# Attention and int8 feed-forward block: tile transposes as DMAs, the int8 product read by ScalarE, late inputs placed in SyncE's order

## The chip, the core and the metric

One core of a Trainium2 chip runs the whole program. The metric is the device time of one execution in microseconds (us). PE is TensorE (PEld its weight load), DVE is VectorE, ACT is ScalarE, POOL is GpSimd, SP is SyncE, and SPq is the queue on which SP issues DMAs.

## The reference

The input is x of 4 x 512 tokens with 256 features. The block is attention, a residual and a layernorm, then a quantized linear layer, a residual and a layernorm:

```python
q, k, v = x@Wq + bq, x@Wk + bk, x@Wv + bv      # 16 query heads, 4 key/value heads, 16 wide
q, k = rope(q), rope(k)
p = softmax(causal(q @ k.T / 4)); x = layernorm(x + (p @ v) @ Wo)
s = max(absmax(x), 1e-7) / 127; qx = clip(round(x / s), -128, 127)      # per token
out = (qx @ weight.T) * s * w_scale + bias     # weight int8, out as float16
x = layernorm(x + out)
```

## The kernel before

The 2048 tokens are 16 tiles of 128 (four for each of the four sequences). Each engine runs a list of steps, written out by hand in `ORDER`; engines meet through semaphores alone, so a step that waits holds up everything behind it on its engine. A step is a letter and a number. For tiles 0 to 15:

- **P, p**: PE projects a tile into queries, keys and values; ACT copies it from PSUM to `qkv` (L493). **R**: POOL (tiles 0 and 1: DVE) applies the rotation and writes `roped`, which has two slots (u % 2): R of tile u waits until T of tile u-2 has read its slot.
- **T, t**: PE turns `roped` by eight 128x128 transposes into `side_ps` (L771); ACT copies that bank to `qkA` (L497, 128x1024). `qkA` holds the turned queries and keys.
- **F, X, K**: PE computes the scores of 32 query tokens for the row maximum ("fronts", L790 and L791, 176 units F0 to F175; tile 15 has the last sixteen, F160 to F175), DVE reduces them (L606, 137 reduces), and POOL splits the maximum into two bf16 numbers (L440).
- **G, f, g**: PE turns the maxima, ACT copies them to `peakT` (L501), and SP writes them as rows of `qkA` with two DMAs (L370). The first score of a tile waits for its g.
- **k**: SP copies the keys of a tile into `kD` with four DMAs (L363), once t of the tile is done. The score of a tile with its own keys waits for it.
- **S, E, W**: PE makes scores (160 units, L727 and L730), ACT takes the exponential (L487), PE weighs the values (L748) into `mix_ps`. **n, r, N**: ACT copies `mix_ps` to `mixs` (L518), DVE takes the reciprocal of the sums, POOL multiplies into `att` (L435).

The rest works on nine groups of one or two tiles (`DENSE`): **U, u, M** turn `att` and multiply by Wo; **s, m, a** are the first layernorm (DVE statistics, POOL moments, ACT the scaling L512, for the last three groups DVE L632); **B, Q, q** quantize; **D, d** turn the integers; **L** is the int8 product on PE (L829), **l** reads it from PSUM on DVE with both scales (L675) into `fo`; **H** adds bias and residual (POOL L464 and L466, for the last three groups DVE); **Z, z, Y** are the second layernorm; **O** stores. `FAST` names the last three groups.

SP issues everything it issues in one queue: five DMAs for x, biases and the first of three `kD` fills, then two more fills of 512 KB, Wo, the int8 weights, two scale and bias tiles and all of x again for the residual (1 MB, L352), and only then the steps k, g and O. Its order begins `k0 g0 k1 k2 g1 g2 g3 g4 k3`. All dense inputs raise one semaphore, `dense_in`; the residual x raises one, `xres_in`.

Of the kernel before, what the change touches and what calls it, by code (L numbers as in the profile page):

```python
# [7 lines left out]
TOK = 128  # L8
# [27 lines left out]
PROB_RING = 8  # L36
DENSE = [(0, 1,), (2, 3,), (4, 5,), (6, 7,), (8, 9,), (10, 11,), (12, 13,), (14,), (15,)]
# [4 lines left out]
LINEAR_ACT = False  # L42
# [3 lines left out]
FOLD = True  # L46
OWN_RING = 3
# [20 lines left out]
def reduces():  # L68

    out, k = [], 0  # L70
    while k < len(FRONTS):
# [18 lines left out]
        P0 P1 P2 T0 P3 T1 F0 F1 F2 F3 F4 F5 T2 F6 F7 F8 F9 P4 F10 F11 G0 F12 P5 F13 F14 F15 T3 F16 F17 S0 F18 T4 F19 F20 S1 W0  # L90
        F21 F22 G1 F23 S2 P6 F24 F25 S3 W1 F26 T5 W2 W3 F27 F28 F29 S4 S5 F30 P7 F31 S6 F32 F33 S7 G2 F34 W4 S8 F35 S9 W5 T6
        W6 F36 F37 W7 W8 S10 S11 F38 T7 S12 F39 W9 F40 F41 S13 S14 W10 W11 F42 P8 F43 F44 S15 S16 F45 P9 F46 S17 F47 F48 P10
        F49 W12 W13 S18 S19 F50 W14 G3 W15 F51 S20 F52 F53 S21 W16 W17 S22 U0 F54 S23 F55 F56 M0 S24 F57 S25 W18 F58 G4 W19
        S26 W20 F59 S27 W21 W22 W23 S28 F60 F61 S29 F62 T8 W24 S30 F63 F64 F65 W25 W26 S31 G5 F66 W27 W28 S32 W29 F67 F68 S33
        F69 S34 F70 P11 F71 S35 F72 S36 W30 F73 S37 F74 S38 W31 W32 S39 W33 W34 S40 W35 F75 F76 F77 W36 S41 W37 W38 S42 F78 G6
        S43 W39 F79 S44 F80 F81 S45 W40 W41 F82 S46 T9 W42 D0 S47 F83 F84 S48 W43 F85 L0 S49 T10 W44 F86 S50 W45 S51 W46 F87
        W47 W48 U1 F88 S52 F89 W49 S53 F90 F91 W50 W51 S54 F92 S55 T11 F93 F94 F95 S56 M1 G7 S57 W52 W53 F96 W54 S58 F97 S59
        F98 W55 S60 W56 F99 S61 W57 W58 F100 F101 S62 W59 W60 F102 P12 F103 S63 F104 S64 W61 W62 G8 U2 F105 F106 W63 S65 P13
        F107 S66 S67 F108 F109 M2 S68 W64 W65 S69 G9 F110 W66 S70 F111 W67 S71 F112 F113 S72 F114 S73 P14 F115 S74 F116 S75
        F117 P15 W68 F118 S76 W69 W70 S77 D1 F119 S78 W71 F120 F121 W72 S79 S80 F122 T12 W73 S81 W74 W75 L1 F123 S82 T13 W76  # L100
        F124 S83 W77 F125 W78 W79 S84 F126 T14 W80 S85 F127 F128 W81 W82 S86 F129 F130 W83 G10 S87 D2 F131 S88 T15 S89 F132
        W84 F133 W85 S90 F134 S91 F135 W86 F136 L2 S92 G11 F137 S93 W87 W88 S94 F138 W89 S95 U3 S96 W90 W91 F139 S97 F140 M3
        S98 F141 S99 W92 W93 F142 S100 F143 W94 S101 W95 W96 W97 S102 W98 F144 G12 S103 S104 W99 F145 W100 F146 W101 S105 S106
        F147 U4 F148 F149 W102 W103 S107 F150 S108 M4 S109 W104 W105 W106 W107 S110 F151 F152 S111 W108 W109 F153 S112 F154
        W110 S113 F155 S114 F156 F157 F158 S115 G13 W111 D3 S116 F159 W112 W113 S117 F160 S118 L3 S119 F161 W114 S120 W115
# [24 lines left out]
        X135 X136 B5 s6 Z3 q5 a6 N14 d5 B6 l5 q6 s7 Z4 a7 B7 d6 q7 l6 Z5 N15 H6 s8 Z6 a8 B8 d7 q8 l7 H7 d8 Z7 l8 H8 Z8 Y6 Y7  # L130
        Y8
# [62 lines left out]
def build(nc, x, xT, wqkv_in, bqkv_in, Wo, wT, w_scale, bias, table, out, own=None):  # L194
# [5 lines left out]
    with ctx:  # L200
# [42 lines left out]
        rden = sb("rden", [128, 2, HEADS], fp32)  # L243
# [19 lines left out]
        mixs = sb("mixs", [128, 2, HEADS * VA], fp32)  # L263
# [33 lines left out]
        x1_ok, x1v_ok, amax_ok, qsc_ok, qrec_ok = sems("x1_ok", "x1v_ok", "amax_ok", "qsc_ok", "qrec_ok")  # L297
        ratio_ok, ratiov_ok, q8_ok = sems("ratio_ok", "ratiov_ok", "q8_ok")
# [37 lines left out]
        def _(sp):  # L336
# [4 lines left out]
            for n in range(OWN_RING if FOLD else 0):  # L341
                sp.dma_start(kD[:, n, :, :, :].rearrange("p g t c -> p (g t c)"), own).then_inc(own_in[n], 16)
                if n == 0:
                    sp.dma_start(xt[:, :, SEQ:], xT[:, :, SEQ:]).then_inc(xt_in[2], 16)
            if not FOLD:
                sp.dma_start(xt[:, :, SEQ:], xT[:, :, SEQ:]).then_inc(xt_in[2], 16)
            sp.dma_start(wo[:, :, :], Wo.rearrange("(c p) d -> p c d", p=128)).then_inc(wo_in, 16)
            sp.dma_start(w8[:, :, :], wT.rearrange("(c p) d -> p c d", p=128)).then_inc(dense_in, 16)
            sp.dma_start(wsc[:, :], w_scale.rearrange("d a -> a d").broadcast_to([128, HID])).then_inc(dense_in, 16)
            for m in range(2):  # L350
                sp.dma_start(bfc[:, m, :], bias.rearrange("(a d) -> a d", a=1).broadcast_to([128, HID])).then_inc(dense_in, 16)
            sp.dma_start(xres[:, :, :], x.rearrange("(s p) d -> p s d", p=128)).then_inc(xres_in, 16)  # L352
# [29 lines left out]
        def _(pool):  # L382
# [21 lines left out]
            for kind, u in steps("gpsimd"):  # L404
                if kind == "R":
# [19 lines left out]
                    if u >= 2:  # L425
                        pool.wait_ge(side_full, side_at("T", u - 2) + 1)
# [113 lines left out]
        def _(dve):  # L540
# [25 lines left out]
            for kind, u in steps("vector"):  # L566
# [299 lines left out]
```

## Time and profile before

| | us |
|---|---|
| median of 2 runs | 162.98 (162.59 to 163.37) |
| profiled execution | 163.0 |
| its span, first to last instruction | 161.1 |
| outside the span | 1.9 |

The time within the span is read from the busy time of each engine, first whole and then in stretches of 10 us; then from the chain of work that ended last, from the cost of one instruction of each kind (groups by line), and from the issues on SP's queue in order of time. Busy TensorE time is modelled and can overlap, so a full stretch is not TensorE at its peak.

### The profile page before, as it was taken

To read this page: it belongs to the slowest core of one execution; us is meant where nothing else is said; L and a number is where in the kernel's file an instruction comes from. 1 tells how busy PE (TensorE), PEld (TensorE's weight loads), DVE (VectorE), ACT (ScalarE), POOL (GpSimd) and SP (SyncE) were. 2 spreads that over 40 slices of the span, in tenths; PEclk is the share of its full clock that TensorE was granted. 3 is DMA by queue.
4 is the path that set the end of the run, shared out by engine and by line. 5 is a ranking of instruction groups with operands and counts; after the bars stand their busy time and mean duration, and the time that the engine had idled before them with its cause. 6 is when DMAs were issued, how large, how long until landed. Compare 5 with 4: busy or idle time off the path is not lost.

```text
span 161.1 us, 4893 instructions
## 1 busy us (share of the span) xinstructions
PE 137.2 (85%) x1699; PEld 90.3 (56%) x1704; DVE 136.6 (85%) x335; ACT 124.1 (77%) x244; POOL 92.8 (58%) x204
## 2 busy tenths in 40 slices
PE   6698859899999999799999999999999797893310
PEld 6154446474776667567657867667677455471000
DVE  3419958798889999799999999999999799899893
ACT  3236458799899989699999999999999798992000
POOL 1056754722469743075269996984947904093892
PEclk9999999999999999999999999999999999999555
DMA  4896501000000111000010000102001101000035
GB/s 154 300 383 169 176 18 22 6 2 0 7 3 18 21 25 21 14 0 2 10 27 12 16 7 18 22 8 77 4 21 22 65 4 67 0 6 0 0 130 195
DMA packets 11017, 8.28 MB, mean 51 GB/s; under 512 B 6385, under 2 KB 9842, under 8 KB 10994
## 3 DMA queue, kind: packets, MB, share of 16 engines
q1 hardware_dynamic: 10706, 7.54, 15.6%
q10 hardware_dynamic: 288, 0.43, 0.8%
q8 instruction: 14, 0.23, 0.6%
q14 instruction: 9, 0.07, 0.2%
HBM read 4.69 MB, written 2.10 MB: 42 GB/s over the span
## 4 chain that ended last, share of the span: by engine, by line
PE 61%; DVE 12%; SPq 8%; DMA 6%; ACT 6%; issue 4%; POOLq 0%; POOL 0%; ACTq 0%; DVEq 0%
PE front_ps L790 15%; PE score_ps L730 11%; PE score_ps L727 7%; PE mix_ps L748 7%; SPq L363 7%; DMA qkA<-peakT 4%; PE side_ps L771 4%; ACT qkA L497 3%; PE side_ps L756 2%; DMA xt<-in_xT 2%; PE front_ps L791 2%; DVE stat L560 2%; ACT prob L487 2%; PE dense_ps L829 2%; PE dense_ps L814 2%
## 5 line engine op out<-in xcount | busy, mean ns | idle before, releaser
L606 DVE TENSOR_REDUCE nmax<-front_ps 128x1 f32<-128x320 f32 (+21 forms) x137 | 88.3, 677 | 12.8 <-PE front_ps L791 11.1
L487 ACT ACTIVATE prob<-score_ps 128x512 bf16<-128x512 f32 x160 | 89.2, 601 | 9.1 <-PE score_ps L730 4.7
L790 PE MATMUL front_ps<-qkA 128*128 128x384 bf16 (+9 forms) x171 | 51.7, 332 | 1.2 <-DVE nmax L606 0.8
L730 PE MATMUL score_ps<-qkA 128*128 128x512 bf16 x96 | 35.3, 380 | 3.5 <-DMA qkA<-peakT 2.6
L791 PE MATMUL front_ps<-tab 128*128 128x32 bf16 (+2 forms) x176 | 32.4, 186 | 0.4
L748 PE MATMUL mix_ps<-qkv,prob 128*128 128x17 bf16 x640 | 31.9, 171 | 0.6 <-ACT prob L487 0.4
L748 PEld LDWEIGHTS mix_ps<-qkv,prob 128*128 128x128 bf16 x640 | 26.7, 96 | 7.1 <-ACT prob L487 1.0
L727 PE MATMUL score_ps<-qkA,kD 128*128 128x128 bf16 x256 | 24.2, 219 | 2.1 <-DMA qkA<-peakT 1.7
L790 PEld LDWEIGHTS front_ps<-qkA 128*128 128x128 bf16 x176 | 17.1, 97 | 10.9 <-issue 5.4
L416 POOL TENSOR_TENSOR rot<-qkv,tab 128x320 bf16<-128x320 bf16 x14 | 10.4, 744 | 15.7 <-ACT qkv L493 15.7
L497 ACT ACTIVATE qkA<-side_ps 128x1024 bf16<-128x1024 bf16 x16 | 16.5, 1034 | 3.5 <-PE side_ps L771 3.4
L791 PEld LDWEIGHTS front_ps<-tab 128*128 128x128 bf16 x176 | 17.2, 98 | 3.6
L727 PEld LDWEIGHTS score_ps<-qkA,kD 128*128 128x128 bf16 x256 | 15.0, 97 | 6.1 <-DMA qkA<-peakT 1.9
L730 PEld LDWEIGHTS score_ps<-qkA 128*128 128x128 bf16 x96 | 8.9, 96 | 10.0 <-ACT prob L487 6.2
L435 POOL TENSOR_TENSOR att<-mixs,rden 128x256 bf16<-128x256 f32 x13 | 8.1, 624 | 10.2 <-DVE rden L614 10.2
L398 POOL TENSOR_TENSOR rstd<-vare,mhalf 128x2 f32<-128x2 f32 (+1 forms) x18 | 12.1, 671 | 0.6
L420 POOL TENSOR_TENSOR rot<-qkv,tab 128x160 bf16<-128x160 bf16 x28 | 12.1, 454 | 0.0
L394 POOL TENSOR_TENSOR vare<-mom,epsc 128x2 f32<-128x2 f32 (+1 forms) x18 | 3.6, 197 | 14.2 <-DVE mom L564 14.1
L771 PE MATMUL side_ps<-tab,roped 128*128 128x128 bf16 x128 | 10.6, 230 | 0.0
L493 ACT ACTIVATE qkv<-side_ps 128x384 bf16<-128x384 f32 x13 | 6.4, 492 | 5.0 <-PE side_ps L759 5.0
L440 POOL TENSOR_TENSOR nmax<-nmax 128x16 bf16<-128x16 f32 x16 | 3.5, 218 | 10.5 <-DVE nmax L606 10.5
L430 POOL TENSOR_TENSOR roped<-rot 128x256 bf16<-128x256 bf16 x14 | 9.3, 666 | 0.0
(73 smaller groups left out, 189.6 us busy)
## 6 DMA issues: line engine op xcount, KB each, us to landing
out<-fo SPq DMA_DIRECT2D x7, 256.0 KB, 2.2
kD<-in_own SPq DMA_DIRECT2D x3, 512.0 KB, 7.6
kD<-qkA SPq DMA_DIRECT2D x64, 16.0 KB, 1.9
xt<-in_xT SPq DMA_DIRECT2D x1, 768.0 KB, 6.9
qkA<-peakT SPq DMA_DIRECT2D x32, 4.0 KB
xt<-in_xT SPq DMA_DIRECT2D x2, 128.0 KB, 4.3
bfc<-in_bias SPq DMA_DIRECT2D x2, 128.0 KB, 8.4
out<-fo SPq DMA_DIRECT2D x2, 128.0 KB, 2.1
```

What stands on the lines that cost most here:

```text
L363: sp.dma_start(kD[rows, u % OWN_RING, g, :, :], qkA[rows, n, GH + g, TOK * i:TOK * (i + 1)].unsqueeze(1).broadcast_to([DH, SUBS, TOK]))\
L398: pool.tensor_tensor(root[:, part], var_eps[:, part], mhalf[:, two], ALU.pow).then_inc(rooted, len(ms))
L420: pool.tensor_tensor(r2[:, :, :, to], a[:, :, :, of], sinr[:, i:i + 1, to].unsqueeze(1).broadcast_to([128, GROUPS, GH + 1, DH // 2]), ALU. ...
L487: act.activation(prob[:, u % PROB_RING, :].rearrange("p (h t c) -> p t h c", h=GH, c=SUB), score_ps[u % SCORE_RING][:, :].rearrange("p (t ...
L497: act.activation(qkA[:, u // TILES, :, TOK * (u % TILES):TOK * (u % TILES + 1)], side_half.rearrange("p (b c) -> p b c", c=TOK), ACT.Copy) ...
L606: dve.tensor_reduce(to, src, AX.X, ALU.max, negate=True).then_inc(max_ok, 1)
L727: mm = pe.matmul(score_ps[u % SCORE_RING][:, TOK * t:TOK * (t + 1)], kD[:, tile % OWN_RING, g, t, :], qkA[:, n, t, TOK * i:TOK * (i + 1)], ...
L730: mm = pe.matmul(score_ps[u % SCORE_RING][:, :].rearrange("p (t c) -> p t c", c=TOK), qkA[:, n, GH + g, TOK * j:TOK * (j + 1)], qkA[:, n, ...
L748: mm = pe.matmul(mixed[:, GH * g + h, :], pr[:, h, :], qkv[:, tile - tile % TILES + j, g, VAT:VAT + VA], start=(j == 0 and g == 0 and h == ...
L771: mm = pe.transpose(to, roped[:, u % 2, e * TOK:(e + 1) * TOK], ident)
L790: pe.matmul(bank, queries, qkA[:, n, GH + g:GH + g + fit, 0:wide], start=True, stop=False)
L791: mm = pe.matmul(bank[:, :, wide - SUB:wide], sel, tri.unsqueeze(1).broadcast_to([128, fit, SUB]), start=False, stop=True)
```

## The change

Seven things are edited.

1. `DMA_TURNS`: tiles 4 to 15 are no longer turned by PE and copied by ACT. SP gets a step T for each: five `dma_start_transpose` from `roped` into `qkA`, one for the keys (128 x 512) and four for the queries (32 x 512 each). T and t of these tiles leave the orders of PE and ACT. F, k and the next R in the slot now wait for all five to land.
2. `LINEAR_ACT = True`: for the first six groups ACT reads the int8 product out of PSUM (L675 on DVE becomes an ACTIVATE of 128x256 per tile, scaled by the token's scale), DVE makes a float copy of that scale (`qscf`, 128x2), and POOL multiplies by the weight scales (one TENSOR_TENSOR of 128x512 float32 per group) ahead of H's two operations.
3. `SUMS_RING = 4`: `mixs` and `rden` have four slots, not two.
4. The two later `kD` fills, the int8 weights, Wo, scales and bias, and the residual x (now four DMAs, one for each sequence) become steps C0 to C7 of SP's order.
5. `dense_in` is split (`w8_in` for the weights), `xres_in` is four semaphores.
6. All orders are written anew. P of the last sequence comes much earlier on PE (P12 after F61, before it was after F102).
7. `POOL_AMAX` is a switch that is off.

```diff
-LINEAR_ACT = False
+LINEAR_ACT = True
+SUMS_RING = 4
+DMA_TURNS = (4, 5, 6, 7, 8, 9, 10, 11, 12, 13, 14, 15, )
+POOL_AMAX = False
     "tensor": """
-        P0 P1 P2 T0 P3 T1 F0 F1 F2 F3 F4 F5 T2 F6 F7 F8 F9 P4 F10 F11 G0 F12 P5 F13 F14 F15 T3 F16 F17 S0 F18 T4 F19 F20 S1 W0
+        P0 P1 T0 P2 F0 T1 F1 F2 F3 P3 F4 F5 F6 F7 T2 F8 F9 F10 F11 P4 F12 G0 F13 F14 F15 P5 F16 F17 T3 F18 F19 S0 F20 F21 G1
...
     "scalar": """
-        p0 p1 p2 t0 t1 p3 t2 p4 f0 p5 t3 E0 t4 E1 f1 E2 p6 E3 t5 E4 E5 p7 n0 E6 E7 f2 E8 E9 t6 E10 E11 E12 t7 E13 E14 p8 E15
+        p0 p1 t0 p2 t1 p3 t2 p4 f0 p5 t3 f1 E0 E1 p6 E2 E3 E4 p7 n0 E5 E6 p8 f2 E7 E8 p9 E9 E10 E11 p10 E12 n1 E13 p11 E14 E15
...
     "gpsimd": """
-        R2 R3 K0 R4 K1 R5 R6 K2 w0 R7 N0 K3 K4 N1 R8 K5 m0 R9 R10 K6 N2 Q0 R11 N3 K7 N4 H0 K8 m1 K9 N5 Q1 m2 R12 R13 K10 R14
-        Q2 R15 N6 H1 K11 K12 N7 z0 N8 H2 m3 N9 Y0 z1 Q3 K13 m4 z2 Y1 N10 Y2 Q4 K14 N11 H3 H4 m5 N12 K15 Q5 m6 m7 H5 z3 z4 m8
-        z5 z6 Y3 Y4 z7 Y5 z8
+        R2 R3 K0 K1 R4 R5 K2 R6 N0 N1 K3 R7 K4 R8 m0 K5 R9 w0 Q0 K6 N2 R10 N3 R11 K7 K8 N4 H0 N5 m1 R12 K9 z0 Q1 m2 Y0 N6 Q2
+        K10 R13 R14 H1 N7 K11 R15 N8 K12 m3 N9 Q3 m4 H2 K13 Q4 z1 N10 K14 Y1 N11 z2 Y2 m5 N12 H3 K15 Q5 m6 H4 H5 m7 z3 Y3 z4
+        m8 z5 z6 Y4 z7 Y5 z8
     """,
     "sync": """
-        k0 g0 k1 k2 g1 g2 g3 g4 k3 k4 g5 k5 k6 k7 g6 g7 g8 k8 k9 g9 k10 g10 k11 k12 g11 k13 O0 g12 g13 k14 k15 O1 g14 g15 O2
-        O3 O4 O5 O6 O7 O8
+        C0 C1 k0 k1 k2 g0 C2 g1 C3 T4 C4 g2 T5 T6 k3 g3 T7 T8 k4 g4 g5 k5 T9 g6 k6 T10 C5 g7 T11 k7 k8 g8 g9 T12 k9 g10 T13
+        k10 C6 T14 g11 C7 k11 k12 T15 g12 g13 k13 g14 k14 O0 k15 g15 O1 O2 O3 O4 O5 O6 O7 O8
     """,
+        def wait_turned(eng, u):
+            if u in DMA_TURNS:
+                eng.wait_ge(turned_in[u % 2], 16 * (SUBS + 1) * sum(v % 2 == u % 2 for v in DMA_TURNS if v <= u))
+            else:
+                eng.wait_ge(side_free, side_at("T", u) + 1)
...
+                elif kind == "T":
+                    n, i = u // TILES, u % TILES
+                    sp.wait_ge(roped_set, 6 if FOLD else 4)
+                    wait_roped(sp, u)
+                    sp.dma_start_transpose(out=qkA[:, n, GH:, TOK * i:TOK * (i + 1)], in_=roped[:, u % 2, GH * TOK:BLOCKS * TOK])\
+                        .then_inc(turned_in[u % 2], 16)
+                    for t in range(SUBS):
+                        sp.dma_start_transpose(out=qkA[:, n, t, TOK * i:TOK * (i + 1)].rearrange("p (h c) -> p h c", c=SUB),
+                                               in_=roped[SUB * t:SUB * (t + 1), u % 2, 0:GH * TOK])\
+                            .then_inc(turned_in[u % 2], 16)
...
                 elif kind == "F":
-                    pe.wait_ge(side_free, side_at("T", tile) + 1)
+                    wait_turned(pe, tile)
```

The step C2 issues two DMAs (int8 weights, Wo), C3 three (scales, bias twice), each other C one. The branch `LINEAR_ACT` was in the kernel before: on POOL `fo = fo * wsc` ahead of `f16 = fo + bias`, on ACT one `activation(fo, dense_ps, Copy, scale=qscf)` for each tile.

## Rows read from the trace of the kernel before

**Rows 1.** The page, its head, busy time and granted clock.

```profile
span 161.1 us, 4893 instructions
PE 137.2 (85%) x1699; PEld 90.3 (56%) x1704; DVE 136.6 (85%) x335; ACT 124.1 (77%) x244; POOL 92.8 (58%) x204
PEclk9999999999999999999999999999999999999555
```

**Rows 2.** Busy time by stretch: PE, PEld, DVE, ACT, POOL, clock, DMA share, GB/s.

```profile
20.00:30.00 10.00, 7.63 (x87) 4.74 (x86) 7.10 (x12) 6.55 (x11) 5.61 (x12) 1.00 0.08 16
100.00:110.00 10.00, 9.61 (x133) 6.51 (x131) 9.50 (x30) 9.76 (x21) 8.27 (x19) 1.00 0.08 17
110.00:120.00 10.00, 9.72 (x146) 7.14 (x145) 9.57 (x25) 9.91 (x23) 7.13 (x19) 1.00 0.11 34
150.00:161.10 11.10, 2.00 (x8) 0.53 (x8) 7.66 (x24) 0.00 (x0) 7.37 (x16) 0.50 0.34 118
```

**Rows 3.** The chain that ended last, in time: start, us, what (beginning, and one later T).

```profile
8.94 0.98 PE side_ps L771 x8
9.94 1.03 ACT qkA L497
12.59 0.32 PE front_ps L790
20.38 1.64 DMA qkA<-peakT
96.08 0.45 PE side_ps L771 x8
```

**Rows 4.** Instructions by line: busy us, mean ns of one, idle before.

```profile
L606 DVE TENSOR_REDUCE nmax<-front_ps 128x1 f32<-128x320 f32 (+21 forms) x137 | 88.3, 677 | 12.8 <-PE front_ps L791 11.1
L497 ACT ACTIVATE qkA<-side_ps 128x1024 bf16<-128x1024 bf16 x16 | 16.5, 1034 | 3.5 <-PE side_ps L771 3.4
L675 DVE SCALAR_TENSOR_TENSOR fo<-dense_ps,qsc,wsc 128x256 f32<-128x256 f32 x16 | 7.1, 476 | 0.8 <-PE dense_ps L829 0.6
L512 ACT ACTIVATE x<-dense_ps,shift,rstd 128x256 bf16<-128x256 f32 x12 | 6.1, 562 | 0.0
L518 ACT ACTIVATE mixs<-mix_ps 128x272 f32<-128x272 f32 x13 | 5.3, 406 | 0.0
L464 POOL TENSOR_TENSOR f<-fo,bfc 128x512 f16<-128x512 f32 x6 | 7.6, 1272 | 0.8 <-DVE fo L675 0.8
L649 DVE RECIPROCAL qrec<-qsc 128x2 f32<-128x2 bf16 (+1 forms) x9 | 1.5, 166 | 0.8
```

**Rows 5.** SP's queue in time: start, us, issues of one kind, start to end.

```profile
1.50 0.48 SPq L339 DMA_DIRECT2D bqkv<-in_bqkv_in  x1
7.02 0.95 SPq L351 DMA_DIRECT2D bfc<-in_bias  x2
8.20 0.77 SPq L352 DMA_DIRECT2D xres<-in_x  x1
10.99 8.66 SPq L363 DMA_DIRECT2D kD<-qkA  x4
21.05 5.19 SPq L363 DMA_DIRECT2D kD<-qkA  x8
26.28 1.20 SPq L370 DMA_DIRECT2D qkA<-peakT  x2
```

**Rows 6.** The key copies' issue (L363) and DMA issues with us to landing.

```profile
L363 SPq DMA_DIRECT2D kD<-qkA x64: 585/596/5752, 11.0 to 123.1; - x64
out<-fo SPq DMA_DIRECT2D x7, 256.0 KB, 2.2
```

**Rows 7.** PE in time: the front F160, the first of tile 15.

```profile
116.18 0.34 PE L790 MATMUL front_ps<-qkA 128*128 128x416 bf16 x1
116.36 0.18 PE L791 MATMUL front_ps<-tab 128*128 128x32 bf16 x1
```

**Rows 8.** POOL in time, late: H5's two operations and the m steps before and after.

```profile
140.84 0.19 POOL L394 TENSOR_TENSOR vare<-mom,epsc 128x1 f32<-128x1 f32 x1 [6.00 <-DVE mom L564]
141.63 1.27 POOL L464 TENSOR_TENSOR f<-fo,bfc 128x512 f16<-128x512 f32 x1
143.05 1.15 POOL L466 TENSOR_TENSOR h<-f,x 128x512 f32<-128x512 f16 x1
```

More of the change, by code:

```diff
@@ L94 @@
[L94 to L105, printed above, removed]
@@ new lines @@
+        F142 F143 W97 S103 W98 W99 F144 S104 U4 W100 W101 S105 F145 W102 W103 S106 F146 M4 S107 S108 F147 F148 W104 S109 F149
+        S110 F150 G12 S111 F151 S112 W105 W106 F152 F153 S113 F154 W107 D3 W108 W109 S114 W110 F155 S115 F156 F157 S116 W111
+        W112 W113 S117 L3 W114 W115 F158 S118 W116 S119 F159 G13 F160 F161 S120 W117 W118 D4 W119 S121 F162 S122 F163 L4 F164
+        F165 S123 S124 W120 W121 U5 F166 S125 W122 F167 W123 S126 G14 M5 S127 W124 F168 W125 S128 W126 F169 S129 W127 F170
@@ L262, in build @@
         qscf = sb("qscf", [128, ALL], fp32)
-        mixs = sb("mixs", [128, 2, HEADS * VA], fp32)
+        mixs = sb("mixs", [128, SUMS_RING, HEADS * VA], fp32)
         qrec = sb("qrec", [128, ALL], fp32)
@@ L283, in sems @@
             return [sem(name) for name in names]
-        table_in, weights_in, bias_in, wo_in, dense_in, xres_in = sems(
-            "table_in", "weights_in", "bias_in", "wo_in", "dense_in", "xres_in")
+        table_in, weights_in, bias_in, wo_in, w8_in, dense_in = sems(
+            "table_in", "weights_in", "bias_in", "wo_in", "w8_in", "dense_in")
+        xres_in = sems(*[f"xres_in{n}" for n in range(BATCH)])
         xt_in = [sem(f"xt_in{n}") for n in range(3)]
@@ L340, in _ @@
             sp.dma_start(xt[:, :, 2 * TOK:SEQ], xT[:, :, 2 * TOK:SEQ]).then_inc(xt_in[1], 16)
[L341 to L352, printed above, removed]
+            if FOLD:
+                sp.dma_start(kD[:, 0, :, :, :].rearrange("p g t c -> p (g t c)"), own).then_inc(own_in[0], 16)
+            sp.dma_start(xt[:, :, SEQ:], xT[:, :, SEQ:]).then_inc(xt_in[2], 16)
             for kind, u in steps("sync"):
@@ L371, in _ @@
                                      peakT[a::2, u, :]).then_inc(peak_in[i], 16)
+                elif kind == "C":
+                    if u < 2:
+                        if FOLD:
+                            sp.dma_start(kD[:, u + 1, :, :, :].rearrange("p g t c -> p (g t c)"), own).then_inc(own_in[u + 1], 16)
+                    elif u == 2:
+                        sp.dma_start(w8[:, :, :], wT.rearrange("(c p) d -> p c d", p=128)).then_inc(w8_in, 16)
+                        sp.dma_start(wo[:, :, :], Wo.rearrange("(c p) d -> p c d", p=128)).then_inc(wo_in, 16)
+                    elif u == 3:
+                        sp.dma_start(wsc[:, :], w_scale.rearrange("d a -> a d").broadcast_to([128, HID])).then_inc(dense_in, 16)
+                        for m in range(2):
+                            sp.dma_start(bfc[:, m, :], bias.rearrange("(a d) -> a d", a=1).broadcast_to([128, HID]))\
+                                .then_inc(dense_in, 16)
+                    else:
+                        n = u - 4
+                        sp.dma_start(xres[:, TILES * n:TILES * (n + 1), :],
+                                     x[SEQ * n:SEQ * (n + 1), :].rearrange("(s p) d -> p s d", p=128)).then_inc(xres_in[n], 16)
                 elif kind == "O":
@@ L446, in _ @@
                     moments(u, mom, vare, nmean, rstd, shift, mom_ok, pre_ok, rstd_ok, shift_ok)
+                elif kind == "A":
+                    ms, part, done = tiles_of(u)
+                    pool.wait_ge(dense_free, dense_at("M", u) + 1)
+                    pool.wait_ge(x1_ok, u + 1)
+                    pool.tensor_reduce(amax[:, part], x1[:, part, :], AX.X, ALU.max,
+                                       apply_absolute_value=True).then_inc(amaxp_ok, len(ms))
+                    pool.wait_ge(amaxp_ok, done)
+                    pool.tensor_scalar(qsc[:, part], amax[:, part], Q_EPS, 1.0 / 127.0, ALU.max, ALU.mult).then_inc(qscp_ok, len(ms))
                 elif kind == "Q":
@@ L516, in _ @@
                     act.wait_ge(weighed, LAST_SCORE[u] + 1)
-                    need(act, att_ok, u - 1)
-                    act.activation(mixs[:, u % 2, :], mix_ps[:, 0:HEADS * VA], ACT.Copy).then_inc(mixed_ok, 1)
+                    need(act, att_ok, u + 1 - SUMS_RING)
+                    act.activation(mixs[:, u % SUMS_RING, :], mix_ps[:, 0:HEADS * VA], ACT.Copy).then_inc(mixed_ok, 1)
                 elif kind == "d":
@@ L613, in _ @@
                     dve.wait_ge(mixed_ok, u + 1)
-                    dve.reciprocal(rden[:, u % 2, :], mixs[:, u % 2, :].rearrange("p (h c) -> p h c", c=VA)[:, :, DH])\
+                    dve.reciprocal(rden[:, u % SUMS_RING, :], mixs[:, u % SUMS_RING, :].rearrange("p (h c) -> p h c", c=VA)[:, :, DH])\
                         .then_inc(den_ok, 1)
@@ L636, in _ @@
                     ms, part, done = tiles_of(u)
-                    dve.wait_ge(dense_free, dense_at("M", u) + 1)
-                    if len(ms) == 2 and u not in FAST:
-                        dve.wait_ge(x1_ok, u + 1)
-                    if len(ms) == 2 and u in FAST:
-                        dve.wait_ge(x1v_ok, u + 1 - FAST[0])
-                    dve.tensor_reduce(amax[:, part], x1[:, part, :], AX.X, ALU.max,
-                                      apply_absolute_value=True).then_inc(amax_ok, len(ms))
-                    dve.wait_ge(amax_ok, done)
-                    dve.tensor_scalar(qsc[:, part], amax[:, part], Q_EPS, 1.0 / 127.0, ALU.max, ALU.mult).then_inc(qsc_ok, len(ms))
-                    dve.wait_ge(qsc_ok, done)
+                    if POOL_AMAX and u not in FAST:
+                        dve.wait_ge(qscp_ok, done)
+                    else:
+                        before = slow_tiles if POOL_AMAX else 0
+                        dve.wait_ge(dense_free, dense_at("M", u) + 1)
+                        if len(ms) == 2 and u not in FAST:
+                            dve.wait_ge(x1_ok, u + 1)
+                        if len(ms) == 2 and u in FAST:
+                            dve.wait_ge(x1v_ok, u + 1 - FAST[0])
+                        dve.tensor_reduce(amax[:, part], x1[:, part, :], AX.X, ALU.max,
+                                          apply_absolute_value=True).then_inc(amax_ok, len(ms))
+                        dve.wait_ge(amax_ok, done - before)
+                        dve.tensor_scalar(qsc[:, part], amax[:, part], Q_EPS, 1.0 / 127.0, ALU.max, ALU.mult)\
+                            .then_inc(qsc_ok, len(ms))
+                        dve.wait_ge(qsc_ok, done - before)
                     if LINEAR_ACT and u not in FAST:
```

98 lines of the change are left out of this document (58 added, 40 removed).

## The prediction

> **What bounds the kernel now.** I read the page's head first, then the stretches. No engine is the bound alone: PE and DVE are each busy 85% of the span, ACT 77% [rows 1]. The stretches show where that average comes from. Between 30 and 130 us three engines are full together: from 100 to 120 us PE has 9.6 and 9.7 of 10 us, DVE 9.5 and 9.6, ACT 9.8 and 9.9 [rows 2]. Ahead of that all three have room (20 to 30 us: 7.6, 7.1, 6.6), and in the last 11 us PE has 2.0 and ACT nothing, while DVE and POOL work through the last layernorm [rows 2]. So relief on one engine alone is worth little in the middle; relief on all three at once is worth about the smallest of the three. The start is a chain of single steps: T0 on PE at 8.94, t0 on ACT, the first front on the chain at 12.59, and the first maxima landed at 22.0 (20.38 + 1.64) [rows 3]. SP's queue is what the change loads most. It now issues 96 DMAs of kinds k and g at about 0.6 us each (8 in 5.19 us, 2 in 1.20 us [rows 5]), about 58 us in a span of 161, so it is mostly free.
>
> **PE.** Twelve groups of eight transposes go. One group takes 0.45 us [rows 3]: 12 x 0.45 = 5.4 us off PE.
>
> **ACT.** Twelve copies of 1.034 us go, 12.4 us. Twelve reads of the int8 product come. The nearest rows are L512 (same shape, scaled, 0.562) and L518 (plain copy, 0.406) [rows 4]; I take 0.55, 6.6 us. Net 5.8 us off, bounds 5.7 to 7.5.
>
> **DVE.** Twelve L675 of 0.476 go, 5.7 us. Six 128x2 copies come, priced as the reciprocal on the same shape, 0.166 [rows 4], 1.0 us. Net 4.7 us off.
>
> **POOL.** Six multiplies of 128x512 come, priced as L464, 1.272 each [rows 4]: 7.6 us more, from 92.8 [rows 1] to 100.4 of 161. It has room on average, but between 100 and 110 us it is busy 8.3 of 10 [rows 2]. The place that could matter is the end: H5 grows from 1.27 + 1.15 to 3.7 us and now stands ahead of m7, where m7 was ahead of it before [rows 8]. Behind m7 waits a7 on DVE. Against that, L5 stands two scores earlier in the order, and DVE loses one pair of L675 there. I cost the end at nothing; without that cover it costs up to the 1.3 us of the new multiply plus the 1.2 of being overtaken, 2.5.
>
> **The middle.** All three full engines are relieved: 5.4, 5.8, 4.7. I take 4.5 us for the time, the smallest less the part that falls outside the full stretch. Bounds: 0 (the relief lands beside waits) and 5.8.
>
> **The start.** T0 no longer stands behind P2 on PE, and F0 no longer behind T1 and P3's place. T1 and a projection are each about 1 us there (T0 0.98 [rows 3]). I take 2.0 us, bounds 0 and 4. The first k0 DMAs took 8.66 us to issue where four later ones take 2.6, the first one 5.75 us [rows 5, 6], behind 1 MB of residual x and the other loads. Those now come after g1. This frees SP in the start, but g0 now stands behind k1 and k2 (5.2 us), so S0 gains about 1.5 us, inside the 2.0.
>
> **The semaphores, rings and splits.** The four slots of `mixs` and split input semaphores only take waits away; none of these waits shows among what I read, so nothing, cover or not.
>
> **The price of T on SP, on which all hangs.** The trace holds no transposing DMA. A plain issue costs 0.48 (one row of biases) to 0.77 us (all of x), 0.596 for the key copies [rows 5, 6]. From above I have only the 5.75 us of the blocked issue. I take 0.70, between the usual one and the longest that was not blocked, since a transpose is a more complex instruction: T = 5 x 0.70 = 3.5 us. Landing: as a 256 KB store, 2.2 us [rows 6], a tile being 256 KB.
>
> Now the sum along SP's new order. T4 stands behind g1 and C3. g1 was issued at 26.28 [rows 5]; 2.0 us earlier, plus 1.2 and 1.5 for C3, T4 starts at 27.0. From T4 to T15 SP must issue ten k steps (10 x 2.6), ten g (10 x 1.2), C4 to C7 (4 x 0.6) and twelve T: 40.4 + 12 T. Tile 15 has landed at 27.0 + 40.4 + 12 T + 2.2 = 69.6 + 12 T. Its first front, F160, ran at 116.4 [rows 7]; with 2.0 us from the start and 3.8 of the 4.5 gained by then it is due at 110.5 or so. So SP keeps up if T is at most 3.4 us, 0.68 an issue. Beyond that everything from F160 on is late: that is 161.1 - 116.4 = 44.7 us, less the remaining 0.7, plus the 1.9 outside the span. **Time = 69.6 + 12 T + 44.0 + 1.9 = 115.5 + 12 T**, when that is more than what the engines need. Two other places are as tight: g3, without slack before, now follows T5, T6 and k3. And R14 and R15 on POOL wait until T12 and T13 have landed (before: until PE had read the slot), with H1, N7, K11 and K12 queued behind them, and g11 and g12 behind those. At T = 3.5 both hide, as the tiles land ahead of their R; a late T delays them as well, which is in the line above and not added.
>
> **The sum.** 163.0 (this execution, the same as the median of 162.98) - 2.0 - 4.5 = 156.5 by the engines. SP's line gives 115.5 + 42 = 157.5 at T = 3.5. I forecast 157.5: SP just becomes the pace.
>
> The rows show a plain issue of 0.596 us and no transposing one [rows 6]. The Trainium skill, page "VectorE: DVE Perf Modes", section "The three transpose paths", puts a 128x128 bf16 transpose at 1309 ns by DMA against 390 on TensorE. It doesn't say what part of that holds the issuing queue; if all of it did, and four times as much for the keys, an estimate by this page is T = 10.5 us and 241 us in all, where my sum has 157.5. The rule speaks against the change, and no run here shows it yet.
>
> **The rivals.**
>
> *SP falls behind (slower).* The issue grows with the data that it describes. The keys' transpose has four times the data of one of the queries'. If the queries' cost 0.59 and the keys' four times that, T = 2.36 + 2.36 = 4.7 us and the time is 115.5 + 56.6 = 172. Fronts of tiles 12 to 15 would wait for landed transposes, and g11 to g15 would stand late behind them. It decides from T = 4.0 on (0.80 an issue, 163.5, no gain left), and gives over 2% slower from 4.23 (166.3). For it: issues do get longer with what they describe, 0.48 to 0.77 [rows 5]. Against it: that is a factor of 1.6 over very different sizes. The skill's page on transpose paths, named above, is on this rival's side, and is why I give it more than the rows alone would.
>
> *The relief is hidden (no change).* PE's busy time is modelled, and DVE has 11.1 us of waits on fronts that need PE [rows 4]. If the middle gives nothing, the start 2.0 stays: 161.0. Or the middle gives its 4.5 and the end takes 2.5 and late g steps 2: 161.0 as well. For it: a list by hand gains only if every queue is in step. Against: three engines are full at once and all three lose work.
>
> *Transposes are as cheap as the smallest issue* (0.59, T = 3.0): SP's line is 151.5, the engines' 156.5 holds, perhaps 155 with the start's upper bound.
>
> **Chances.** Forecast and cheap transposes together 0.49 (155 to 159.7, T under 3.7), hidden relief or T between 3.7 and 4.2: 0.19 (within 2%), SP behind: 0.32. 2% is 3.3 us, about what a measurement of this kernel can tell from no change: faster is below 159.7, slower above 166.2. The range reaches from 155 (the engines' sum with a little more from the start) to 173 (T = 4.8), leaving out some 0.04 below and 0.15 above. The forecast case's own range is 155 to 159.7.
>
> **What the profile after would show.** SP's transposing issues at 0.70 us, 60 of them, and the queue nearly full from 27 to 110 us. PE without L771 beyond tile 3, and PE and ACT each 5 to 6 us less busy, DVE 4.7 less, POOL 7.6 more. The first front about 2 us earlier. F160 near 111. If fronts wait for DMA `qkA` from `roped` by more than a few us in all, SP or the landing is the pace and the forecast is low. If a transpose takes over 0.8 us of SP, or lands in much over 2.2 us, it is wrong on the slow side. If PE and DVE show the same idle time as before while less busy, the relief went into waits.

## The result and the profile after

| | before | after |
|---|---|---|
| median | 162.54 us (10 runs) | 198.34 us (11 runs) |
| ratio to before | | 1.215, interval 1.209 to 1.221 |
| profiled execution: time, span | 163.0, 161.1 | 199.1, 197.3 |

The change makes the kernel 22% slower; 157.5 was forecast, with a range to 173. The ratio leaves out the executions in the slower of the two states that this program shows from run to run; the two medians with all of them give 1.220. The page of the kernel after (span; busy time; share of the span in the chain that ended last, by engine and by line):

```profile
span 197.3 us, 4766 instructions
...
PE 142.1 (72%) x1604; PEld 90.4 (46%) x1608; DVE 136.3 (69%) x329; ACT 120.2 (61%) x244; POOL 100.1 (51%) x210
...
PEclk9879999699579966999579995899579999999855
...
SPq 51%; DVE 17%; PE 16%; issue 6%; DMA 5%; ACT 2%; POOL 1%; POOLq 0%; DVEq 0%; ACTq 0%
SPq L388 26%; SPq L378 11%; SPq L385 6%; SPq L395 6%; DVE nmax L658 4%; PE front_ps L844 4%; PE score_ps L787 3%; DVE stat L612 2%; DMA qkA<-roped 2%; DMA qkA<-peakT 2%; DMA xt<-in_xT 2%; DVE amax L698 1%; DVE x L684 1%; DVE q L718 1%; PE score_ps L784 1%
```

[rows 1] had three engines at 77 to 85% of 161 us; now none is over 72% of 197. Half of the chain is SPq, the time in which SP is issuing. L385 and L388 are the transposes of keys and queries, L378 the k step, L395 the g step. No engine does much more work than before; they wait. The waits (who, for whom: us, times, longest) show for what:

```profile
DVE nmax L658 <- PE front_ps L845: 45.9, 37, 6.1
ACT prob L539 <- PE score_ps L787: 22.5, 19, 5.2
...
POOL roped L470 <- DMA qkA<-roped: 17.8, 5, 6.1
...
PEld front_ps L844 <- DMA qkA<-roped: 10.8, 5, 4.4
PE score_ps L787 <- DMA qkA<-peakT: 10.6, 5, 3.7
```

DVE waits 45.9 us for fronts where it waited 11.1 [rows 4]. The fronts wait for turned tiles (`qkA` from `roped`), and the scores for the peaks that stand behind the transposes in the queue. SP's own queue, in time (start, us, what), shows it full: here the first tile T4, then one round, then T15 and the g steps that were late behind it.

```profile
22.00 1.09 SPq L395 DMA_DIRECT2D qkA<-peakT  x2
23.14 0.44 SPq L406 DMA_DIRECT2D wsc<-in_w_scale  x1
23.62 0.91 SPq L408 DMA_DIRECT2D bfc<-in_bias  x2
24.63 1.32 SPq L385 DMA_TRANSPOSE qkA<-roped  x1
26.00 6.54 SPq L388 DMA_TRANSPOSE qkA<-roped  x4
...
120.73 1.21 SPq L385 DMA_TRANSPOSE qkA<-roped  x1
121.98 5.08 SPq L388 DMA_TRANSPOSE qkA<-roped  x4
127.18 3.55 SPq L378 DMA_DIRECT2D kD<-qkA  x4
...
145.01 1.23 SPq L385 DMA_TRANSPOSE qkA<-roped  x1
146.28 5.81 SPq L388 DMA_TRANSPOSE qkA<-roped  x4
152.14 2.73 SPq L395 DMA_DIRECT2D qkA<-peakT  x4
```

And the transposes themselves (shortest, median, longest in ns): the queries' L388 with its time to landing, counted from the start of the issue, then the keys' L385:

```profile
L388 SPq DMA_TRANSPOSE qkA<-roped x48: 1228/1239/2697, 26.0 to 150.9; - x48
...
DMA to landing us min/median/max: 2.3/2.4/5.7
...
L385 SPq DMA_TRANSPOSE qkA<-roped x12: 1206/1222/1323, 24.6 to 145.0; - x12
```

The usual issue holds the queue 1.24 us, twice the 0.596 of a plain one [rows 6]. The sixty sum to 80.4 us, 1.34 each in the mean, since seven of them take about 2 us or more; with about 0.04 us between issues T is 6.9 us a tile, not 3.5.

### The profile page after: what moved, and what is told of

Read it like the earlier page. It is cut to its first block, busy times and chain, and to the rows that moved or that the text cites. A ratio compares the mean times of both kernels' runs of the same rounds, so it can differ in the third digit from the quotient of the medians.

```text
span 197.3 us, 4766 instructions
## 1 busy us (share of the span) xinstructions
PE 142.1 (72%) x1604; PEld 90.4 (46%) x1608; DVE 136.3 (69%) x329; ACT 120.2 (61%) x244; POOL 100.1 (51%) x210
## 4 chain that ended last, share of the span: by engine, by line
SPq 51%; DVE 17%; PE 16%; issue 6%; DMA 5%; ACT 2%; POOL 1%; POOLq 0%; DVEq 0%; ACTq 0%
SPq L388 26%; SPq L378 11%; SPq L385 6%; SPq L395 6%; DVE nmax L658 4%; PE front_ps L844 4%; PE score_ps L787 3%; DVE stat L612 2%; DMA qkA<-roped 2%; DMA qkA<-peakT 2%; DMA xt<-in_xT 2%; DVE amax L698 1%; DVE x L684 1%; DVE q L718 1%; PE score_ps L784 1%
## 5 line engine op out<-in xcount | busy, mean ns | idle before, releaser
L658 DVE TENSOR_REDUCE nmax<-front_ps 128x1 f32<-128x320 f32 (+21 forms) x137 | 89.3, 680 | 47.6 <-PE front_ps L845 45.9
L539 ACT ACTIVATE prob<-score_ps 128x512 bf16<-128x512 f32 x160 | 89.7, 597 | 43.8 <-PE score_ps L787 22.5
L844 PE MATMUL front_ps<-qkA 128*128 128x384 bf16 (+9 forms) x172 | 56.3, 357 | 12.6 <-DMA qkA<-roped 10.0
L787 PE MATMUL score_ps<-qkA 128*128 128x512 bf16 x96 | 38.7, 420 | 11.5 <-DMA qkA<-peakT 10.6
L784 PE MATMUL score_ps<-qkA,kD 128*128 128x128 bf16 x256 | 25.6, 228 | 13.6 <-DMA kD<-qkA 6.9
L845 PE MATMUL front_ps<-tab 128*128 128x32 bf16 (+2 forms) x176 | 33.9, 194 | 0.6 <-issue 0.5
L805 PE MATMUL mix_ps<-qkv,prob 128*128 128x17 bf16 x640 | 33.7, 172 | 0.0
L805 PEld LDWEIGHTS mix_ps<-qkv,prob 128*128 128x128 bf16 x640 | 28.7, 99 | 8.9 <-issue 2.0
L470 POOL TENSOR_TENSOR roped<-rot 128x64 bf16<-128x64 bf16 x14 | 4.3, 305 | 19.0 <-DMA qkA<-roped 17.8
L502 POOL TENSOR_SCALAR ratio<-x,qrec 128x256 bf16<-128x256 bf16 x12 | 5.6, 475 | 15.7 <-DVE qrec L706 15.7
L516 POOL TENSOR_TENSOR f<-fo,bfc 128x512 f16<-128x512 f32 x6 | 7.6, 1264 | 0.9
```

What stands on the lines that cost most here:

```text
L539: act.activation(prob[:, u % PROB_RING, :].rearrange("p (h t c) -> p t h c", h=GH, c=SUB), score_ps[u % SCORE_RING][:, :].rearrange("p (t ...
L658: dve.tensor_reduce(to, src, AX.X, ALU.max, negate=True).then_inc(max_ok, 1)
L784: mm = pe.matmul(score_ps[u % SCORE_RING][:, TOK * t:TOK * (t + 1)], kD[:, tile % OWN_RING, g, t, :], qkA[:, n, t, TOK * i:TOK * (i + 1)], ...
L787: mm = pe.matmul(score_ps[u % SCORE_RING][:, :].rearrange("p (t c) -> p t c", c=TOK), qkA[:, n, GH + g, TOK * j:TOK * (j + 1)], qkA[:, n, ...
L805: mm = pe.matmul(mixed[:, GH * g + h, :], pr[:, h, :], qkv[:, tile - tile % TILES + j, g, VAT:VAT + VA], start=(j == 0 and g == 0 and h == ...
L844: pe.matmul(bank, queries, qkA[:, n, GH + g:GH + g + fit, 0:wide], start=True, stop=False)
```

## The experiments

In all of them "before" is the kernel before on the same chip in the same job (164.0, 163.4 and 164.3 us in the three jobs).

**The price of an issue, by itself.** Behind the last store of the kernel before, nothing changed ahead of it:

```diff
+            for _ in range(3):
+                sp.dma_start_transpose(out=flat[:, 0:32], in_=roped[0:32, 0, 0:128]).then_inc(probe, 16)
+                n += 16
+                sp.wait_ge(probe, n)
...
```

> The kernel before, and behind its last store a row of DMAs on SyncE, each alone and waited for: three transposes each of 32x128, 32x512, 128x512 and 128x1024, then six of 32x512 with no wait between, then four plain copies of 128x1024. Theory A1, an issue costs by the transposing instruction, not by its data: all alone at 1.2 to 1.3 us, plain copies 0.6. Theory A2, the issue costs by data: 128x1024 takes eight times what 32x512 takes beyond a fixed part, and 32x128 is well under 1 us. The time is longer than before by the row itself, some 50 us.

The rows are, in order, 32x128, 32x512, 128x512 and 128x1024 alone, six of 32x512 in a row, and the plain copy of 128x1024, and the landing of the two of 128x1024:

```profile
L383 SPq DMA_TRANSPOSE kD<-roped x3: 1089/1095/1196, 160.5 to 165.1; - x3
L387 SPq DMA_TRANSPOSE kD<-roped x3: 1162/1163/1199, 167.3 to 172.0; - x3
L391 SPq DMA_TRANSPOSE kD<-roped x3: 1190/1191/1192, 174.3 to 179.2; - x3
L395 SPq DMA_TRANSPOSE kD<-roped x3: 1232/1232/1232, 181.6 to 187.8; - x3
...
DMA to landing us min/median/max: 3.0/3.1/3.1
...
L399 SPq DMA_TRANSPOSE kD<-roped x6: 1162/1239/1241, 190.9 to 197.2; - x6
...
L404 SPq DMA_DIRECT2D kD<-roped x4: 465/488/558, 199.6 to 206.6; - x4
...
DMA to landing us min/median/max: 2.3/2.3/2.4
```

Thirty-two times the data cost 1.23 us where the smallest cost 1.10. All are a little under what was expected (1.2 to 1.3, a plain one 0.6), but theory A1 holds and A2 falls: nearly all of the price is that of the instruction, and five small ones cost nearly five times one large one. Alone, one after the other, or amid the kernel makes little difference to the usual issue (1.16 to 1.24).

**One transposing DMA per tile.** The four issues for the queries are dropped and the fifth takes all of `roped`:

```diff
...
-                    sp.dma_start_transpose(out=qkA[:, n, GH:, TOK * i:TOK * (i + 1)], in_=roped[:, u % 2, GH * TOK:BLOCKS * TOK])\
+                    sp.dma_start_transpose(out=qkA[:, n, :, TOK * i:TOK * (i + 1)], in_=roped[:, u % 2, 0:BLOCKS * TOK])\
                         .then_inc(turned_in[u % 2], 16)
-                    for t in range(SUBS):
...
```

> The kernel after with one transposing DMA per tile (128 x 1024) where it has five; the queries of a tile then lie in another order in qkA, so the output is another, while every other instruction and order is as in the kernel after. Theory A, SyncE's queue is the pace through the number of transposing issues: one issue of about 1.3 us per tile gives 115.5 + 12 x 1.3 = 131 by the line of the prediction, so the engines set the time, 155 to 160 us, and SyncE has idle time again. Theory B, the time is lost to how transposes land or to what they do to other DMAs: the same data is moved, so above 180 us stay. Theory C, the new orders of the engines are at fault: also above 180.

157.7 us, ratio 0.961 (0.955 to 0.967): faster than before by 4%, with the same bytes turned by DMA, and with all orders of the kernel after. (Its queries lie in another order in `qkA`, so it does not compute the block; the work is the same.)

```profile
span 156.0 us, 4722 instructions
...
PE 133.5 (86%) x1608; PEld 85.7 (55%) x1608; DVE 134.2 (86%) x329; ACT 119.2 (76%) x244; POOL 100.3 (64%) x210
...
PE 56%; DVE 27%; DMA 5%; issue 5%; ACT 3%; POOL 2%; POOLq 0%; SPq 0%; DVEq 0%; ACTq 0%
```

SPq has gone from 51% of the chain to 0. Theories B and C both fall: the four further issues per tile are worth 40.6 us (198.3 less 157.7, in two jobs), more than the whole loss of 35.8.

**Two, three and four issues per tile.** The queries are cut into one, two or three DMAs, for instance:

```diff
-                    for t in range(SUBS):
-                        sp.dma_start_transpose(out=qkA[:, n, t, TOK * i:TOK * (i + 1)].rearrange("p (h c) -> p h c", c=SUB),
-                                               in_=roped[SUB * t:SUB * (t + 1), u % 2, 0:GH * TOK])\
+                    for lo, hi in ((0, 64), (64, 128)):
+                        sp.dma_start_transpose(out=qkA[:, n, 0:GH, TOK * i + lo:TOK * i + hi], in_=roped[lo:hi, u % 2, 0:GH * TOK])\
```

> The kernel after with two transposing DMAs per tile (keys 128x512, queries 128x512, the latter in another order, so another output). T = 2 x 1.27 = 2.5 us, SyncE's line 145.7: not binding, 156 to 160 us by theory A. If every issue costs its share of time, as a straight line from one (157.7) to five (198.3): 168 us.

> The kernel after with three transposing DMAs per tile (keys 128x512, queries 2 of 64x512, in another order, so another output). T = 3.8 us: by the line 115.5 + 12 x 3.8 = 161.1; 158 to 165 by theory A, where SyncE's queue begins to bind. By a straight line from one to five: 178 us.

> The kernel after with four transposing DMAs per tile (keys 128x512, queries 64x512 and 2 of 32x512, in another order, so another output). T = 5.1 to 5.4 us: by the line 177 to 180. By a straight line from one to five: 188 us.

| issues per tile | T, measured | line 115.5 + 12 T | time | ratio to before |
|---|---|---|---|---|
| 1 | 1.4 | 132 | 157.7 | 0.961 (0.955 to 0.967) |
| 2 | 2.8 | 149 | 156.5 | 0.954 (0.946 to 0.962) |
| 3 | 4.2 | 165 | 167.7 | 1.020 (1.009 to 1.030) |
| 4 | 5.4 | 181 | 183.1 | 1.119 (1.107 to 1.130) |
| 5 (after) | 6.9 | 198 | 198.3 | 1.215 (1.209 to 1.221) |

T is the sum of all transposing issues of the run over twelve, plus 0.04 us for each. This is a floor and a slope, not one straight line: up to two issues the engines set the time, and from three on each issue adds 15.4 and 15.2 us, which is 12 x 1.27. The sums that I gave for three and four (161 and 177 to 180) were 7 and 3 to 6 us low, and both ranges were missed. With the T that was measured the line is still 2 us low for both; the rest is that some issues take about 2 us (below), which I had not counted. The rival, a straight line from one issue to five, fails more clearly: it asked for 168, 178 and 188 us, and the runs gave 156.5, 167.7 and 183.1.

**Five plain DMAs in place of the five.** The prediction's own price on SP's queue:

```diff
-                    sp.dma_start_transpose(out=qkA[:, n, GH:, TOK * i:TOK * (i + 1)], in_=roped[:, u % 2, GH * TOK:BLOCKS * TOK])\
-                        .then_inc(turned_in[u % 2], 16)
+                    sp.wait_ge(peak_in[0], 32)
+                    sp.dma_start(qkA[:, n, GH:, TOK * i:TOK * (i + 1)], qkA[:, 0, GH:, 0:TOK]).then_inc(turned_in[u % 2], 16)
...
-                        sp.dma_start_transpose(out=qkA[:, n, t, TOK * i:TOK * (i + 1)].rearrange("p (h c) -> p h c", c=SUB),
+                        sp.dma_start(qkA[:, n, t, TOK * i:TOK * (i + 1)], qkA[:, 0, t, 0:TOK]).then_inc(turned_in[u % 2], 16)
```

> The kernel after with each of the five transposing DMAs of a tile replaced by a plain DMA of the same bytes that copies the turned tile 0 into the tile's place (so the output is another); orders, waits and the number of issues are as after. It prices an issue as the prediction did, about 0.6 us, T = 3.0. Theory A, the price of the transposing issue times its number is the whole loss: SyncE's line is 115.5 + 12 x 3.0 = 151.5, so the engines set the time, 155 to 160 us. Theory B, the number of DMAs on the queue or their waits is the loss, whatever each costs: above 180 us.

161.1 us, ratio 0.982 (0.974 to 0.991), 1.1 above the band given and 37 under the kernel after. The issues:

```profile
L386 SPq DMA_DIRECT2D qkA<-qkA x12: 619/675/1431, 24.0 to 108.5; - x12
...
L388 SPq DMA_DIRECT2D qkA<-qkA x48: 596/602/1244, 24.7 to 112.0; - x48
```

The number of DMAs and their waits are those of the kernel after, but for one wait more on the first maxima; the price is half, and the loss is gone. An issue took 0.66 us in the mean, so T, counted as in the table, is 3.5 us: just the price that the prediction took. At this price the change would have been nearly what it said, 161.1 against 157.5. The line gives 157.3; why it took 3.8 us more, and 3.4 more than with one issue, these runs do not show.

**The turns alone on the kernel before**, with its orders on the four other engines, its product on DVE and its inputs at the start; SP's order has the T steps where the kernel after has them:

```diff
 LINEAR_ACT = False
...
+DMA_TURNS = (4, 5, 6, 7, 8, 9, 10, 11, 12, 13, 14, 15, )
...
+        C0 C1 C2 C3 C4 C5 C6 C7 k0 g0 k1 k2 g1 T4 g2 T5 T6 k3 g3 T7 T8 k4 g4 g5 k5 T9 g6 k6 T10 g7 T11 k7 k8 g8 g9 T12 k9 g10
+        T13 k10 T14 g11 k11 k12 T15 g12 g13 k13 g14 k14 O0 k15 g15 O1 O2 O3 O4 O5 O6 O7 O8
```

> The kernel before with the DMA turns alone: T on SyncE for tiles 4 to 15 in the sequence that the kernel after has, all inputs issued at the start, product on DVE, two slots, the other engines' orders as before without T and t. Theory A: 190 to 205 us, the whole loss. Theory C: under 175, since the orders of PE, ACT, DVE and POOL are the old ones.

203.0 us, ratio 1.231 (1.216 to 1.245), as theory A expected: the turns alone bring the whole loss. What the other parts and the new orders win back is small: 1.231 against 1.215, with intervals that overlap.

**The product alone (with the four slots), and the kernel with one issue without it.** In both the place of l in the order is mine, behind the same fronts or scores as L on PE. The first of the two, against the kernel before:

```diff
+SUMS_RING = 4
...
-LINEAR_ACT = False
+LINEAR_ACT = True
...
+DMA_TURNS = ()
...
```

> The kernel before with the int8 product of the first six groups read by ACT and scaled on POOL, and four slots, alone; tiles are turned by PE and ACT as before. ACT is full from 30 to 130 us and gets 6.6 us more, DVE 4.7 less. If ACT is as much the bound as DVE: 164 to 168 us. If the relief of DVE decides: 158 to 161.

> The kernel with one transposing DMA per tile (queries in another order in qkA, so another output), with the int8 product of the first six groups back on DVE and one operation less on POOL. DVE gets 4.7 us more, ACT 6.6 less. If the smallest of three reliefs decides, as the prediction had it, DVE then has none and the time is 160 to 163 us against 157.7; if the relief of PE and ACT by the turns is what counts: 156 to 159.

168.6 us alone, ratio 1.036 (1.030 to 1.042): ACT was full and got more. Taken out of the kernel with one issue: 164.2 us, ratio 1.006 (1.001 to 1.011), against 0.961 with it. Both lie just above the ranges given for the rule "the smallest of the three reliefs decides" (164 to 168, 160 to 163) and far from the other ones. So the product through ACT loses 3.6% where ACT still copies all tiles and goes with a gain of 4.5% where twelve of its copies are gone. Neither part wins alone, which agrees with the rule in both directions; that my places for l have no part in it is not shown.

**The late inputs alone.**

```diff
-        k0 g0 k1 k2 g1 g2 g3 g4 k3 k4 g5 k5 k6 k7 g6 g7 g8 k8 k9 g9 k10 g10 k11 k12 g11 k13 O0 g12 g13 k14 k15 O1 g14 g15 O2
+        C0 C1 k0 g0 C2 k1 k2 g1 C3 g2 g3 C4 g4 k3 k4 g5 k5 k6 k7 g6 g7 C5 g8 k8 k9 g9 k10 C6 g10 k11 k12 g11 C7 k13 O0 g12 g13
...
```

> The kernel before with the late inputs as steps of SyncE's order alone (C0 C1 first, C2 after g0, C3 after g1, C4 after g3, C5 after g7, C6 after k10, C7 after g11), all other orders as before. If the first key copies were slow because of the residual x ahead of them, their 8.66 us of issue shrinks to about 3 and the first score comes 1 to 2 us earlier: 161 to 162.5 us. If that time is hidden behind the fronts: within 0.5 us of before.

163.6 us, ratio 1.007 (1.003 to 1.012), no gain. First SP's queue; then PE's first score of the second tile, in the kernel before and here, and a later wait of PE here; then the engines in one stretch (us, PE, PEld, DVE, ACT, POOL, clock, DMA share, GB/s):

```profile
8.89 2.67 SPq L380 DMA_DIRECT2D kD<-qkA  x4
14.83 1.25 SPq L397 DMA_DIRECT2D qkA<-peakT  x2
```

```profile
28.71 0.59 PE L730 MATMUL score_ps<-qkA 128*128 128x512 bf16 x2 [0.71 <-DMA qkA<-peakT]
...
26.02 1.01 PE L789 MATMUL score_ps<-qkA 128*128 128x512 bf16 x2 [2.42 <-DMA qkA<-peakT]
...
46.79 0.27 PE L869 MATMUL dense_ps<-xres,tab 128*128 128x256 bf16 x1 [1.85 <-DMA xres<-in_x]
```

```profile
25.00:30.00 5.00, 3.98 (x14) 1.40 (x15) 1.36 (x3) 2.44 (x5) 1.05 (x3) 0.53 0.31 67
```

The key copies do take 2.7 us where they took 8.66 [rows 5], and g0 is issued at 14.8, not 19.7. The start does gain: the first score runs at 17.4 us where it ran at 22.1, and the first one of the second tile 2.7 us sooner (26.02 against 28.71). Then the lead goes. PE had waited 2.4 us ahead of 26.02, and from 25 to 30 us its granted clock was 0.53, nearly all of it the lower of its two levels (1.2 of 2.4 GHz), where the kernel before had 1.00 [rows 2]. The same steps on PE up to the transposes of the seventh tile took 6.4 us where they had taken 3.7, with no idle time between them, and these transposes began at 32.45, as before (32.44). After that PE waited 1.85 us for the first quarter of the residual x, which C4 had issued only at 43.8; the kernel before has no such wait there. From there on this execution ran about 1.5 us behind that of the kernel before. So what the start had won went in the slow stretch, and one input placed too late cost about what was then missing; no run takes the two apart.

**Two that say little about the turns.** The kernel after with T and t back on PE and ACT:

> The kernel after without DMA turns: T and t of tiles 4 to 15 are back on PE and ACT at about the fronts where the kernel before has them, all else (product on ACT, late inputs, four slots, new orders) as after. Theory A (SyncE's queue): back to 158 to 164 us, since no transposing DMA is issued. Theory C (the new orders or the product through ACT and POOL): above 175.

179.3 us, ratio 1.091. And the kernel before with only the keys turned by DMA, one issue per tile:

> The kernel before with only the keys of tiles 4 to 15 turned by DMA, one transposing issue of 1.2 us per tile; the queries stay on PE (four transposes) and ACT (a copy of 128x512, about 0.55 us where the whole took 1.03), inputs issued at the start, product on DVE, other orders as before. SyncE gets 12 x 1.25 = 15 us, which it has free. PE loses 2.7 us, ACT 5.8, DVE nothing. If SyncE's queue alone made the change slow: no slower than before, 159 to 163 us. If a transposing DMA hurts in itself (landing, other DMAs behind it): above 167.

176.9 us, ratio 1.086. Both missed theory A's number by far (158 to 164, 159 to 163), and by what was written ahead of them they fall to the other side: the first to theory C, the orders, which had above 175, the second to a harm of the transposing DMA in itself, which had above 167. The kernel with one issue per tile speaks against both, with the same new orders and the same bytes turned at 157.7 us. What made these two slow is my reading and was not tested: that the places which I gave T and t in the written orders cost more than the edit. In the first, ACT stood at its copies until PE had turned the tile; in the second, SP stood at T12 until POOL had the rope ready, with k8 and k9 queued behind it:

```profile
ACT qkA L550 <- PE side_ps L826: 16.2, 15, 4.7
```

```profile
SPq L354 <- POOL roped L469: 6.9, 1, 6.9
```

I draw no verdict on the new orders with the turns on PE, or on turned keys, from them.

## Why the prediction was wrong

**The failed step** is "The price of T on SP, on which all hangs", one term of the sum: 0.70 us for a transposing issue. It is 1.24 (1.34 in the mean, with the seven long ones), and T is 6.9 us, not 3.5. The reasoning for it was at fault too. I set the value between two plain issues, the usual and the longest, though the trace held no row of the instruction, and let the only row above them (5.75) count for nothing. The price in the Trainium skill, page "VectorE: DVE Perf Modes", section "The three transpose paths", 1309 ns, was weighed by its worst reading, as growing with the data. Read as one price for each instruction, it is an estimate of T = 6.5 (5 x 1.309) and 194 us. The runs come near that reading (1.09 to 1.24 us), which the page does not state.

**The line held.** "Time = 115.5 + 12 T" gives 198.3 with the measured T; the kernel takes 198.3. Part of that is luck. T4 began at 24.6 where I had 27.0, and from there to the end of T15's issues, at 152.1, it took 4 us more than the line has. I had added a landing of 2.2 us behind the last issue, but that row counts from the start of the issue: T15's last DMA, issued at 150.9, landed at 153.2, 1.1 us behind the end of its issue, where the line has 152.4. The first front of tile 15 ran only at 155.5, and from there to the end it is 41.8 us, where I had 44.0 inside the span (from 116.4, though the front's row starts at 116.18 [rows 7]). Three and four issues are 2 to 3 us above the line.

**The point at which it turns** was given as T = 4.0 (163.5, no gain left); three issues, T = 4.2, take 167.7, 2% over before. So the rival "SP falls behind" was the right one, with its mechanism in each part: transposed tiles late for fronts, g steps late behind them, POOL stuck at R ahead of H, N and K (17.8 us at L470). Only its price was low, and its reason wrong, for it let the issue grow with the data. At 0.32 it had too little chance for a term with nothing but far bounds, and a range that ended at T = 4.8 was too short.

**The engines' part.** "156.5 by the engines" is what shows once the queue is out of the way: 157.7 and 156.5 us. By item, in the kernel with one issue against [rows 1]: POOL 100.3 us (100.4 forecast), ACT 4.9 off (5.8), PE 3.7 off (5.4), DVE 2.4 off (4.7). POOL was hit; the three others were all given too much, DVE by half, and the time came out nearly right all the same. The reduces of the fronts on DVE show where it came from (the kernel before, then the one with one issue; their first and last start):

```profile
L606 DVE TENSOR_REDUCE nmax<-front_ps x137: 282/614/1227, 12.3 to 130.9; 128x1 f32<-128x288 f32 x8, 128x1 f32<-128x320 f32 x8, 128x1 f32<-128x352 f32 x8, 128x1 f32<-128x384 f32 x8
...
L654 DVE TENSOR_REDUCE nmax<-front_ps x137: 281/614/1228, 10.3 to 124.4; 128x1 f32<-128x288 f32 x8, 128x1 f32<-128x320 f32 x8, 128x1 f32<-128x352 f32 x8, 128x1 f32<-128x384 f32 x8
  PE front_ps L841: 7.6, 15
```

The 41st of these 137 reduces began at 41.4 us, 1.1 earlier than in the profile of the kernel before (1.7 earlier than in the run with the row of prices); the last began 6.5 earlier; the span ended 5.1 earlier (156.0 against 161.1). So the start gave 1.1 to 1.7 where I had 2.0, the middle about 5 where I had 4.5, and the end cost 1.4 where I had nothing. DVE also waited less for fronts, 7.6 us against 11.1 [rows 4], which was not in my sum and stands beside the 2.4 us of work that it lost.

**The first front.** It ran at 9.1 us in the kernel after and at 11.85 in the profile of the kernel before, 2.8 later. This difference can't be put down to the change: in the run with the row of prices, which up to its last store is the kernel before, it ran at 9.4 us. The first score, at 22.1 in both of these and at 20.8 in the kernel after, did gain the 1.3 us that I had for g0 (1.5).

**The late inputs** were counted within the 2.0 of the start. Alone they bring nothing, as shown above. **The rings and split semaphores** at nothing: not tried by themselves.

**The rival "the relief is hidden"** does not hold where the queue is free: one issue per tile gains 3.9%. The product alone relieves DVE and comes out slower, as it loads ACT; that is a cost, not a hidden gain.

## What to carry to other kernels

Count what a queue must issue, in instructions and at a measured price each, before work is moved to it: here 60 DMAs with 80 us of issue, on a queue that had 58 us of key and peak copies already, decided everything, and the bytes played almost no part. Where the trace has no row of an instruction, measure it first behind the last store of a kernel that exists, or let the range run to a price that is several times the nearest row. And if a DMA's price is one per instruction, ask first how few instructions can do it: two per tile took 4.6% less time than before, five took 22% more. (The layout of the queries, 32 tokens of four heads side by side, is why the change needs four; a version with fewer issues and queries in the right order was not made, so these runs show no kernel to replace the one before.)

## What was unexpected

- A transposing DMA holds SP's queue for 1.09 us at 32x128 and 1.23 us at 128x1024, a plain one of 128x1024 for 0.49. From the start of the issue to the landing it is 2.2 us for the small one, 3.1 for the large, 2.3 for the plain one. Less the issue itself that leaves 1.1, 1.9 and 1.8: the data shows in this part, and a large transpose is there as fast as a plain copy.
- Of the 60 issues in the kernel after, seven took 1.9 to 2.7 us; a key copy now and then took longer too (3.55 us for four at 127.18, where 2.6 is usual). The row of six behind the store had none. What holds up these issues is open.
- With the engines waiting, the granted clock of TensorE fell again and again (digits 5 and 6 in the page's row, 0.868 on average against 0.965), as it did early in the kernel with late inputs alone. How much of the 36 us is the slower clock and how much the wait itself was not separated; with one issue both were gone, at a mean clock of 0.957.
